# Staging rotated queries and keys without their zeros and sinks, in pieces of 128 and 256 bytes

### Which function is being tuned?

```python
# x: (2, 4096, 2048); 32 heads of 64; window 64; 16 sinks a head
xn = layernorm(x)
q, k, v = split(xn @ Wqkv.T + bqkv); q, k = rope(q), rope(k)
# blocks of 64 queries against 3 blocks of keys, |i - j| <= 64
s_band = where(mask, q @ kband.T * scale, -inf)
s_sink = q @ sinks.T * scale
p = softmax(concat([s_sink, s_band]))
s = (p[:, :16] @ sinks + p[:, 16:] @ vband) @ Wo.T + bo
g = silu(ffn(xn))         # silu(gate) * up, then down; inner size 8192
return x + s * g
```

### What was edited?

Queries are staged without the zeros between them and keys without the sinks, so the staging tiles become plain rows. Each query copy writes 16 pieces of 64 elements (128 bytes) a partition into its half of the blocks, each key copy nine pieces of 128 elements (256 bytes). The two `q_bd` buffers are zeroed whole once, at the start, by GpSimd. The sinks are copied by GpSimd straight into the keys, one copy a group, from a table repacked on the host; the wait for them moves from the key copies to the first score tile.

```diff
-            at_q = 0 if j // 2 else 64
             for half in range(2):
-                s.dma_start(out=q_bd[g % 2][lo:lo + 32, j % 2, :, :],
-                            in_=st_q[half][32 * j:32 * j + 32, at_q:at_q + 2048].rearrange(
-                                "p (n c) -> p n c", n=16)).then_inc(s_qst[g % 2], 16)
+                h, lo = j // 2, (j // 2) * 64 + half * 32
+                s.dma_start(out=q_bd[g % 2][lo:lo + 32, j % 2, :, 64 * h:64 * h + 64],
+                            in_=st_q[half][32 * j:32 * j + 32, :].rearrange("p (n q) -> p n q", n=16)
+                            ).then_inc(s_qst[g % 2], 16)
...
         def stage_k(s, g, j):
             if j == 0:
                 s.wait_ge(s_comb, 5 * g + 5)
-                s.wait_ge(s_ks, g + 1)
...
-                s.dma_start(out=k_f[g % 2][lo:lo + 32, j % 2, :, :],
-                            in_=st_k[half][32 * j:32 * j + 32, :, :]).then_inc(s_kst[g % 2], 16)
+                s.dma_start(out=k_f[g % 2][lo:lo + 32, j % 2, :, 0:128],
+                            in_=st_k[half][32 * j:32 * j + 32, :].rearrange("p (t c) -> p t c", t=NT)
+                            ).then_inc(s_kst[g % 2], 16)
...
         def rope_sum(p, g, m, is_q, part):
...
+            p.tensor_tensor(st[0][:, lo:lo + ln], r[0][:, 0:ln], r[2][:, 0:ln], OP.subtract)
+            p.tensor_tensor(st[1][:, lo:lo + ln], r[1][:, 0:ln], r[3][:, 0:ln], OP.add).then_inc(s_comb, 1)
...
         def lay_sinks(p, g):
             if g == 0:
                 p.wait_ge(s_msk, 48)
...
-            p.tensor_copy(st_k[0][:, :, 128:144], sinkt[:, 0, g, :].unsqueeze(1).to_broadcast([128, NT, NS]))
-            p.tensor_copy(st_k[1][:, :, 128:144], sinkt[:, 1, g, :].unsqueeze(1).to_broadcast([128, NT, NS])
+            if g >= 2:
+                p.wait_ge(s_sc, 16 * (g - 1))
+            p.tensor_copy(k_f[g % 2][:, :, :, 128:144],
+                          sinkt[:, 2 * g:2 * g + 2, :].unsqueeze(2).to_broadcast([128, 2, NT, NS])
                           ).then_inc(s_ks, 1)
...
-            p.memset(st_q[0][:], 0.0).then_inc(s_zst, 1)
-            p.memset(st_q[1][:], 0.0).then_inc(s_zst, 1)
+            p.memset(q_bd[0][:], 0.0).then_inc(s_zst, 1)
+            p.memset(q_bd[1][:], 0.0).then_inc(s_zst, 1)
...
                 t.wait_ge(s_kst[g % 2], 128 * (g // 2 + 1))
+                t.wait_ge(s_ks, g + 1)
```

More of the change, by code:

```diff
@@ L87, in build_program2 @@
         masks = at("masks_bf", c0 + 512, [128, 4, 2, 64], BF16)
-        sinkt = at("sinkt_bf", c0 + 2176, [128, 2, NQUAD, NS], BF16)
+        sinkt = at("sinkt_bf", c0 + 2176, [128, 16, NS], BF16)
         sinkn = at("sinkn_bf", c0 + 2688, [NS, 2048], BF16)
@@ L108, in build_program2 @@
         rot = [at(f"rot{i}", O_T + 2048 * i, [128, 512], F32) for i in range(8)]
[L109 to L113, removed]
+        st_q = [at(f"st_q{i}", O_G + 2048 * i, [128, TOK], BF16) for i in range(2)]
+        st_k = [at("st_k0", O_G + 4096, [128, EXT], BF16), at("st_k1", O_X + 9088, [128, EXT], BF16)]
+        ck_t = at("ck_t", O_H, [128, EXT], F32)
+        sk_t = at("sk_t", O_H + 4608, [128, EXT], F32)
+        st_v = [at(f"st_v{i}", O_H + 9216 + 2304 * i, [128, EXT], BF16) for i in range(2)]
         cq_t = at("cq_t", O_S + 16384, [128, TOK], F32)
         sq_t = at("sq_t", O_S + 20480, [128, TOK], F32)
-        o_att = O_GSB + 320
+        o_att = O_GSB
         q_bd = [at(f"q_bd{i}", o_att + 26176 * i, [128, 2, 16, 128], BF16) for i in range(2)]
@@ L268, in stage_q @@
                     s.wait_ge(s_sc, 16 * (g - 1))
-            at_q = 0 if j // 2 else 64
+                if g <= 1:
+                    s.wait_ge(s_zst, 3)
             for half in range(2):
-                lo = (j // 2) * 64 + half * 32
-                s.dma_start(out=q_bd[g % 2][lo:lo + 32, j % 2, :, :],
-                            in_=st_q[half][32 * j:32 * j + 32, at_q:at_q + 2048].rearrange(
-                                "p (n c) -> p n c", n=16)).then_inc(s_qst[g % 2], 16)
+                h, lo = j // 2, (j // 2) * 64 + half * 32
+                s.dma_start(out=q_bd[g % 2][lo:lo + 32, j % 2, :, 64 * h:64 * h + 64],
+                            in_=st_q[half][32 * j:32 * j + 32, :].rearrange("p (n q) -> p n q", n=16)
+                            ).then_inc(s_qst[g % 2], 16)
         def stage_k(s, g, j):
@@ L420, in rope_sum @@
             lo, ln = (512 * part, 512) if is_q else (384 * part, 384)
+            st = st_q if is_q else st_k
             r = rot[4 * (m % 2):4 * (m % 2) + 4]
             p.wait_ge(s_rope, 2 * (m + 1))
[L423 to L441, removed]
+            if g >= 1:
+                p.wait_ge((s_qst if is_q else s_kst)[(g - 1) % 2], 128 * ((g - 1) // 2 + 1))
+            p.tensor_tensor(st[0][:, lo:lo + ln], r[0][:, 0:ln], r[2][:, 0:ln], OP.subtract)
+            p.tensor_tensor(st[1][:, lo:lo + ln], r[1][:, 0:ln], r[3][:, 0:ln], OP.add).then_inc(s_comb, 1)
         def lay_sinks(p, g):
@@ L445, in lay_sinks @@
                 p.wait_ge(s_msk, 48)
-                p.wait_ge(s_tr, 2 * NT)
-            else:
-                p.wait_ge(s_kst[(g - 1) % 2], 128 * ((g - 1) // 2 + 1))
-            p.tensor_copy(st_k[0][:, :, 128:144], sinkt[:, 0, g, :].unsqueeze(1).to_broadcast([128, NT, NS]))
-            p.tensor_copy(st_k[1][:, :, 128:144], sinkt[:, 1, g, :].unsqueeze(1).to_broadcast([128, NT, NS])
+            if g >= 2:
+                p.wait_ge(s_sc, 16 * (g - 1))
+            p.tensor_copy(k_f[g % 2][:, :, :, 128:144],
+                          sinkt[:, 2 * g:2 * g + 2, :].unsqueeze(2).to_broadcast([128, 2, NT, NS])
                           ).then_inc(s_ks, 1)
@@ L506, in run_gpsimd @@
             p.dma_start(out=masks[:], in_=d_masks.rearrange("p (v a c) -> p v a c", v=4, a=2)).then_inc(s_msk, 16)
-            p.dma_start(out=sinkt[:], in_=d_sinkt.rearrange("p (h g s) -> p h g s", h=2, g=NQUAD)
+            p.dma_start(out=sinkt[:], in_=d_sinkt.rearrange("p (c s) -> p c s", c=16)
                         ).then_inc(s_msk, 16)
@@ L1107, in _prep_inputs @@
     bias_pc[:, 48:64] = bo.reshape(16, 128).T
-    sinks_t = np.ascontiguousarray(
-        sinks.reshape(8, 4, NS, 2, 32)[:, [0, 2, 1, 3]].transpose(1, 4, 3, 0, 2)).reshape(128, 16 * NS)
+    sinks_t = np.ascontiguousarray(sinks.reshape(16, 2, NS, DH).transpose(1, 3, 0, 2)).reshape(128, 16 * NS)
     sinks_n = np.ascontiguousarray(sinks.transpose(1, 0, 2)).reshape(NS, 2048)
```

### Where does the old version spend its time?

One profiled execution on the slowest core, in us unless ns is written; L12 is line 12 of the kernel. 1 busy time (PEld: TensorE's weight loads), 2 busy tenths in 40 slices (PEclk: granted clock), 3 DMA queues, 4 the chain that ended last, 5 costly groups with the idle time before them and its releaser, 6 DMA issues.

```text
span 1881.8 us, 29507 instructions; the slowest of 8 cores (1858.7 to 1881.8 us)
## 1 busy us (share of the span) xinstructions
PE 1774.5 (94%) x9104; PEld 867.7 (46%) x9104; DVE 970.4 (52%) x1580; ACT 447.9 (24%) x1195; POOL 644.5 (34%) x824
## 2 busy tenths in 40 slices
PE   3899989959978999999999999999999999999999
PEld 2556546535533444444444444444444444444444
DVE  5545545634857446445545634644554554554343
ACT  2225545524445102202201201210220220122100
POOL 2245645625646304403412421431440341242000
PEclk9999999979989999999999999999999999999999
DMA  8389999989865444444444444444444444447794
GB/s 222 90 161 171 160 148 170 151 101 167 135 121 102 91 79 84 85 81 89 87 82 78 84 87 79 90 80 77 88 86 80 85 90 79 79 88 151 166 226 153
DMA packets 148935, 212.69 MB, mean 113 GB/s; under 512 B 96928, under 2 KB 99232, under 8 KB 147632
## 3 DMA queue, kind: packets, MB, share of 16 engines
q0 software_dynamic: 37328, 134.53, 42.1%
q1 hardware_dynamic: 111456, 76.29, 19.9%
HBM read 292.26 MB, written 12.58 MB: 162 GB/s over the span
## 4 chain that ended last, share of the span: by engine, by line
PE 75%; SPq 7%; DMA 5%; issue 4%; POOL 3%; DVE 3%; ACT 2%; DVEq 0%; ACTq 0%; POOLq 0%
PE bank L655 36%; PE bank L676 24%; PE bank L580 8%; PE bank L691 6%; SPq L317 4%; DMA k_f<-st_k 3%; SPq L284 2%; DMA p_t<-p_bf 1%; SPq L272 1%; POOL snap L466 1%; POOL snap L468 1%; DMA bias<-bias_pc 1%; PE bank L595 1%; POOL hid L483 1%; ACT xn L945 0%
## 5 line engine op out<-in xcount | busy, mean ns | idle before, releaser
L655 PE MATMUL bank<-xn,ws 128*128 128x512 bf16 x2048 | 466.2, 380 | 6.4 <-ACT snap L1000 4.0
L676 PE MATMUL bank<-hid,ring 128*128 128x512 bf16 x2048 | 443.3, 379 | 4.4 <-POOL hid L483 4.4
L580 PE MATMUL bank<-xn,ring 128*128 128x384 bf16 (+1 forms) x2048 | 391.8, 347 | 6.1 <-ACT xn L945 6.1
L655 PEld LDWEIGHTS bank<-xn,ws 128*128 128x128 bf16 x2048 | 200.0, 98 | 247.4 <-issue 10.6
L676 PEld LDWEIGHTS bank<-hid,ring 128*128 128x128 bf16 x2048 | 199.8, 98 | 247.9 <-issue 8.1
L1000 ACT ACTIVATE snap<-bank 128x512 f32<-128x512 f32 x192 | 113.8, 597 | 770.2 <-PE bank L655 568.6
L580 PEld LDWEIGHTS bank<-xn,ring 128*128 128x128 bf16 x2048 | 199.1, 100 | 159.2 <-issue 23.2
L918 DVE TENSOR_TENSOR g_sb<-g_sb,bank 128x512 f32<-128x512 f32 x224 | 154.0, 688 | 224.2 <-PE bank L676 224.2
L655 PE MATMUL bank<-xs,ring 128*128 128x512 bf16 x1024 | 231.9, 379 | 2.4 <-ACT snap L1000 2.4
L805 DVE TENSOR_TENSOR ws<-ring,ring 128x1024 bf16<-128x1024 bf16 x192 | 167.3, 872 | 74.8 <-PE bank L655 74.2
L466 POOL TENSOR_TENSOR snap<-snap,snap 128x512 f32<-128x512 f32 x64 | 81.4, 1272 | 285.4 <-ACT snap L1000 285.4
(11 more groups left out here) (82 smaller groups left out, 1397.4 us busy)
## 6 DMA issues: line engine op xcount, KB each, us to landing
ring<-wgu_pack POOLq DMA_DIRECT2D x128, 512.0 KB, 5.3
ring<-wd_pack POOLq DMA_DIRECT2D x64, 512.0 KB, 5.5
ring<-wqkv_pack POOLq DMA_DIRECT2D x48, 512.0 KB, 9.7
u_buf<-u_ext SPq DMA_DIRECT2D x9, 1024.0 KB, 14.9
q_bd<-st_q SPq DMA_DIRECT2D x64, 128.0 KB, 7.4
x_buf<-x_feat SPq DMA_DIRECT2D x16, 512.0 KB, 7.9
ring<-wo_pack POOLq DMA_DIRECT2D x16, 512.0 KB, 7.8
out<-r_buf SPq DMA_DIRECT2D x32, 256.0 KB, 5.3
```

Of the source, the lines that this page charges most:

```text
L580: ins = t.matmul(bank[n % 4][:, 0:ln], ring[w][:, kc * 128:(kc + 1) * 128], xn[:, kc, lo:lo + ln], start=(kc == 0), stop=(kc == 15))
L655: ins = t.matmul(bank[bk][:], wt[:, kc * 128:(kc + 1) * 128], x[:, kc, :], start=(first and kc == 0), stop=(kc == 7), skip_group_check=True)
L676: ins = t.matmul(bank[4 + n % 4][:], wt[:, (8 * x + kc) * 128:(8 * x + kc + 1) * 128], hid[:, kc, hf * 512:(hf + 1) * 512], start=(kc == 0 ...
```

### What were the times without the change?

| what | value |
|---|---|
| time, median of 3 runs | 1882.93 us (1874.48 to 1883.41) |
| the profiled execution's own time; its span on the slowest core | 1883.38 us; 1881.8 us |
| TensorE busy in the span | 1774.5 us (94%) |
| VectorE, ScalarE, GpSimd busy | 970.4, 447.9, 644.5 us |
| chain that ended last: PE; SyncE's queue; DMA | 75%; 7%; 5% |
| 340 to 400 us: TensorE busy; granted clock; DMA share | 41.16 us; 0.88; 1.09 |
| 620 to 1700 us: TensorE busy; granted clock; DMA share | 1076.15 us; 1.00; 0.47 |

### What was predicted before the run?

It took DMA time on already full engines, through SyncE's backed-up queue, as the bound; about 2.5 us a group, 15 to 20 us over seven groups, added to the time before gave 1898 us, range 1862 to 1935.

### What happened to the run time?

The edit cost 1.0% of the run time.

The kernel takes 1900.91 us (median of 8 runs) against 1881.41 us before: 19.5 us more, a ratio of 1.010 with a 95% interval of 1.0067 to 1.0133. In some executions the cores of one die ran several per cent longer; medians in this document include these executions, while ratios with their intervals, and times given as means over the cores, leave them out. The profiled execution took 1899.16 us, with a span of 1897.6 us on its slowest core (core 3).

What follows compares the result with a forecast made beforehand.

Steps and rivals of the forecast that it cites:

- That DMA time and not bytes decides: Between about 94 and 530 us, SyncE's backed-up queue was said to make DMA time count, not the halved query bytes.
- The price of a piece: Each new packet of query and key copies was priced at 46 ns, the mean of SyncE's hardware queue.
- the surplus: Extra DMA work per engine over six groups: 110 us for 38,400 new packets against 72 us for 3,072 old, 38 us more.
- the 355 us of the estimate: Profiled stretch, 175 to 530 us, where SyncE's hardware queue spent 61.8% of 16 engines on 75,884 packets.
- Stalled issues: SyncE held while issuing; with later keys, put at about 2.5 us a group on the path, no separate size.
- Which waits grow: TensorE was to wait longer through later keys; transposed probabilities, 7.3 us of waits before, were given no growth.
- 15 to 20 us on the path: Total loss from later keys and stalled issues: about 2.5 us a group over seven groups, the rest hidden behind projections.
- Zeroing and sinks worth little: GpSimd's larger zeroing ends before its first weight load needs it; sinks no longer hold up key copies; both worth little.
- The way to a faster kernel: Rival: 128-byte pieces well under 46 ns, keys earlier, about half the waits gone, about 1863 us; faster by over 0.5%: 0.26.
- the 38.0 us of waits: TensorE's six waits before the change, at first score tiles of head groups, for the group's eight key copies to land.

### Why the forecast of a slower kernel was right, and which of its steps failed

The forecast was 1898 us, within 1862 to 1935; the kernel took 1900.91. The main cause is the number of pieces in a query copy, 512 instead of 32. SyncE issues the copies into a queue that shares the DMA engines with the weight loads, and there its issues stall; key copies and transposes of probabilities stand behind them and come late, and TensorE waits. The kernel before with its query copies cut into 512 pieces, and nothing else of the change, was slower by a ratio of 1.0082 (1.0043 to 1.0122), where the whole change gave 1.010 (1.0067 to 1.0133); with the query half of the change alone the ratio was 1.006 (1.0016 to 1.0104), and with the keys and sinks alone 0.9985 (0.9959 to 1.0011).

- **That DMA time and not bytes decides: half right.** Bytes did not help; but neither did time on the engines decide. It fell, and the kernel got slower. What decided was how long SyncE was held while issuing: on the chain of work that ended last, from 90 to 640 us and as means over the cores, its issues took 179.8 us instead of 97.9, while the landing of key copies fell from 47.5 to 31.5 and that of the transposes of probabilities from 26.1 to 24.1.
- **The price of a piece: wrong, and with it the surplus.** The forecast priced every new packet at 46 ns, the mean of the hardware queue, and got 38 us more work per engine over six groups. That mean mixed short packets with long ones. By the trace's packet records from 94 to 540 us, a 128-byte packet took 16.8 ns in the mean (13 in the median) and a 256-byte packet, transposes among them, 26.4; at these means the 38,400 new packets come to about 49 us per engine (an estimate), where the forecast had 110. Over the 355 us of the estimate the queue's share fell from 61.8% to 51.2%, from 219 to 182 us per engine: 37 us less, not 38 us more.
- **Stalled issues: right, and the main part of the mechanism.** The forecast named them beside later keys, without a price of their own. On the slowest cores the first group's eight query issues took 19.68 us instead of 7.51. They lasted 5.36 us when the weight loads beside them were left out, so making 512 descriptors does not by itself take that long; the stall needs the weights' traffic. Part of it is not new: the kernel before was held at the two value transposes behind the keys (11.6 us in the median, now 2.8). SyncE was through with the first group's copies and value transposes 6.8 us later (124.7 us instead of 117.9), and the hold now stands ahead of the keys. As means over the cores, from 90 to 650 us, SyncE spent 70.7 us on query issues instead of 44.3 and 208.9 on transposes of probabilities instead of 187.6, while those of the values fell from 56.7 to 29.9.
- **Which waits grow: half of it was missed.** The forecast spoke of later keys and not of later probabilities. As means over the cores, the wait for keys grew by 4.4 us and that for probabilities by 7.9; each wait is short, but they come oftener (8 instead of 4 on the slowest core).
- **15 to 20 us on the path: right in size by luck.** It was a guess of 2.5 us in each of seven groups, from a surplus that did not exist. In the profiled executions the median lag was 5.8 us at the first group's scores, 15.5 at the third's, and 14 to 17 from there on. With the weights of the second group left out of both kernels the first stall was gone, and they still differed by 16.3 us as the mean over the cores, against about 20; the lag then grew at later groups. Which later group pays is not settled.
- **Zeroing and sinks worth little: right.** The zeroing of `q_bd` took 3.53 us a buffer and the zeroing at the start ended at 11 us, ahead of the first weight load at 13.29 us; the sinks are part of the key half, which alone cost nothing that shows in the time.
- **The way to a faster kernel: its condition came true, its consequence did not.** It said that pieces well under 46 ns would bring keys earlier and save half of the 38.0 us of waits. The pieces were that cheap, and a key copy did land in 6.2 us instead of 9.9, but it was issued later, and the waits did not shrink.

The Trainium skill, "DMA: Bandwidth & Descriptors", section "Why small descriptors are slow (HBM only)", says that copies within SBUF do not suffer the penalty of small descriptors. The trace agrees only in part, and the measurement decides: at the 10th percentile a 128-byte packet took 11 ns, about 12 bytes a ns, and a 4096-byte packet of the same queue 159 ns, about 26 bytes a ns. The loss came from the issues, of which that section does not speak. The Trainium skill's section "Rules for kernel authors" on the same page says that DMAs issued from different engines run on the same 16 DMA engines and interleave; the kernel with the weights left out, with its issues of 5.36 us, agrees.

Open stays how the queue comes to hold SyncE: how many packets it takes before it blocks, and by what rule the engines turn from it to the weights' queue, was not measured. What the trace shows is the outcome: from 94 to 122 us the weights' queue held 64.6% of the engines' time and SyncE's queue 21.3%, and with the weights left out SyncE's queue held 42.1%.

The waits for keys and probabilities make 12.3 of the 17.1 us by which the profiled executions differ in their mean span. Another 3.8 us are projections at a lower clock: their matmuls were busy 394.4 us instead of 390.6 as means over the cores, at a mean granted clock of 0.948 instead of 0.956 from 90 to 640 us, a mix of its two levels, while TensorE waited more.

### What carries over to other kernels?

Halving the bytes of a copy by cutting it into pieces can cost time even when each piece is cheap: look at how long the issuing engine is held per issue (its longest issue, and what stands behind it in the queue), not at the DMA share. Where copies, transposes and latency-bound work go through one queue, count the packets that each puts in front of the next. The count is a warning and not a price: 288 pieces in each key copy cost nothing that showed in the time, 512 in each query copy about 1%. And price a new packet by packets of its own size in the trace, not by a queue's mean.

### What was not expected of the hardware?

- Time on the DMA engines and time in the queue moved in opposite ways: over the whole kernel the hardware queue went from 111,456 packets at 19.9% of 16 engines to 158,560 at 17.7%, while single query issues of SyncE grew to 9.99 us on the slowest core, where the longest there had been 2.72 us before.
- The same eight copies of 512 pieces were issued in 19.68 us beside weight loads and in 5.36 us without them.
- Equal-looking stalls did not cost the same: with the key copies cut instead of the queries the eight key issues of the first group took 15.53 us, and the kernel's time did not grow (ratio 0.9985, 0.9959 to 1.0011). The stall had only moved, from the transposes of values behind the keys (11.6 us before, 2.9 then) to the keys themselves.
